# A gated delta-rule block followed by local attention: fewer filler matmuls between the recurrence and the layers, and a rebuilt prologue

### What does this kernel compute?

```python
x = x + attn_ref(layernorm(x))    # block 1: gated delta rule, H=16 heads, DK=DV=64, D=128
x = x + ffn_ref(layernorm(x))     # block 2: two layers of local attention and a GELU feed-forward

# block 1, with xn = layernorm(x)
h = silu(causal_conv4(rmsnorm(xn) * norm_in_w) + conv_b)
q, k, v = h @ q_w, h @ k_w, h @ v_w                  # q and k divided by their norms
alpha, beta = sigmoid(h @ alpha_w + alpha_b), sigmoid(h @ beta_w + beta_b)
s = s * alpha; u = k^T s; s = s + beta * k (v - u)^T; out = s^T q      # scan over the tokens
gate = sigmoid(silu(xn @ u1_w + u1_b) @ u2_w + u2_b)
y = xn + (rmsnorm(out) * head_norm_w) @ out_w * gate
y = y + (silu(rmsnorm(y) @ ff_w1) * (rmsnorm(y) @ ff_w3)) @ ff_w2
```

### Which lines change?

- Prologue: mean and variance come from `bn_stats` and `bn_aggr` per chunk of 128 tokens. Both inverse roots come from the variance: one square root with eps, and one with (1 + RMS eps) as scale and the product of both eps as bias, whose inverse is the product of the two norms. The rows for the convolution are made and turned before those for the gate, chunk by chunk; three places of filler matmuls are new; half of GpSimd's memsets start earlier; `hT` is made ahead of `g1`.
- Stage B's start: keys, queries and alpha are projected first, beta behind them, the gate last; the gate's sigmoid moves into ScalarE's first step.
- Between recurrence and layers: the fillers `5 x T` before the last `turn_y` become `T + 2 * C` (T is 512 columns, C is 128), `4 x T` behind `project` become one, and in stage C 5 become 2 and 7 become 2. ScalarE loads stage C's table at the end of stage B. The first projection of layer 0 waits for its own first group of `shifted` alone, and no longer for `x_done`.

```diff
--- before.py
+++ after.py
@@ -170,20 +170,17 @@
...
-        tsum = sb("tsum", [P, NC]); mean = sb("mean", [P, NC]); ssq = sb("ssq", [P, NC]); sd = sb("sd", [P, NC])
-        r = sb("r", [P, NC]); part = sb("part", [P, NC]); ms = sb("ms", [P, NC]); sd_ms = sb("sd_ms", [P, NC])
-        r_ms = sb("r_ms", [P, NC])
-
-        xm, sq, xn, xr = (tiles[k][:, 0:T].rearrange("p (c d) -> p c d", d=D) for k in ("qs", "al", "ka", "tot"))
+        st = sb("st", [P, NC, 6]); mv = sb("mv", [P, NC, 2]); sd = sb("sd", [P, 2, NC]); r = sb("r", [P, 2, NC])
+
+        xn, xr = (tiles[k][:, 0:T].rearrange("p (c d) -> p c d", d=D) for k in ("ka", "tot"))
...
@@ -199,21 +196,29 @@
         @block.tensor
         def _(pe):
             credit(pe, signals["tensor"])
-            def turn(bank, rows, done):
+            def turn(bank, rows, done, made=None):
                 for c in range(NC):
+                    if made is not None:
+                        pe.wait_ge(made, c + 1)
                     mm = nc.tensor.transpose(bank[:, c * C:(c + 1) * C], rows[:, c, :], ident[:, :])
                 mm.then_inc(done, 1)
+
+            def keep_busy(bank, count, n):
+
+                for _ in range(count):
+                    nc.tensor.matmul(bank[:, 0:n], ident[:, :], x[:, 0:n // C, :].rearrange("p c d -> p (c d)"), start=True, stop=True)
 
             pe.wait_ge(ident_in, 16)
             pe.wait_ge(x_in, 16)
             turn(pX, x, x_turned)
-            pe.wait_ge(normed, 1)
-            turn(pN, xn, xn_turned)
-            pe.wait_ge(scaled, 1)
-            turn(pR, xr, xr_turned)
+            keep_busy(pG, 2, C)
+            turn(pR, xr, xr_turned, scaled)
+            turn(pN, xn, xn_turned, normed)
+            keep_busy(pG, 2, C)
             pe.wait_ge(columns_in, 16)
             pe.wait_ge(xn_copy, 1)
             nc.tensor.matmul(pG[0:R, :], u1_w[:, :], xnT[:, 0, :], start=True, stop=True).then_inc(u1_mm, 1)
+            keep_busy(pN, 1, C)
 
         @block.scalar
         def _(act):
@@ -223,23 +228,20 @@
             act.wait_ge(ident_in, 16)
             for part in (0, Q):
                 nc.scalar.activation(tiles["ident64"][part:part + Q, :], ident[part:part + Q, part:part + Q], ACT.Copy)
-            act.wait_ge(centred, 1)
-            nc.scalar.activation(sq, xm, ACT.Square).then_inc(squared, 1)
+            act.wait_ge(moments, NC)
+            nc.scalar.activation(sd[:, 1, :], mv[:, :, 1], ACT.Sqrt, bias=keep["both_eps"][:, :], scale=1.0 + RMS_EPS)
+            nc.scalar.activation(sd[:, 0, :], mv[:, :, 1], ACT.Sqrt, bias=keep["ln_eps"][:, :]).then_inc(var_sqrt, 1)
             act.wait_ge(x_turned, 1)
             nc.scalar.activation(xT[:, 0, :], pX[:, :], ACT.Copy)
-            act.wait_ge(summed, 1)
-            nc.scalar.activation(sd[:, :], ssq[:, :], ACT.Sqrt, bias=keep["ln_eps"][:, :], scale=1.0 / D).then_inc(var_sqrt, 1)
-            act.wait_ge(stats, 5)
-            nc.scalar.activation(sd_ms[:, :], ms[:, :], ACT.Sqrt, bias=keep["rms_eps"][:, :], scale=1.0 / D).then_inc(ms_sqrt, 1)
             act.wait_ge(xn_turned, 1)
             nc.scalar.activation(xnT[:, 0, :], pN[:, :], ACT.Copy).then_inc(xn_copy, 1)
 
             nc.scalar.preload_act_table_set("silu_and_others")
+            act.wait_ge(conv, KCONV)
+            nc.scalar.activation(hT[:, 0, :], cv[:, :], ACT.Silu)
             act.wait_ge(columns_in, 16)
             act.wait_ge(u1_mm, 1)
             nc.scalar.activation(g1, pG[0:R, :], ACT.Silu, bias=u1_b[:, :])
-            act.wait_ge(conv, KCONV)
-            nc.scalar.activation(hT[:, 0, :], cv[:, :], ACT.Silu)
 
         @block.vector
         def _(dve):
@@ -247,31 +249,21 @@
 
             nc.vector.memset(tiles["nrm"][:], 1.0)
             dve.wait_ge(x_in, 16)
-            nc.vector.tensor_reduce(tsum[:, :], x[:, :, :], AX.X, ALU.add).then_inc(stats, 1)
-            dve.wait_ge(stats, 1)
-            nc.vector.tensor_scalar(mean[:, :], tsum[:, :], 1.0 / D, None, ALU.mult).then_inc(stats, 1)
-            dve.wait_ge(stats, 2)
-            nc.vector.tensor_tensor(xm, x[:, :, :], tokens(mean), ALU.subtract).then_inc(centred, 1)
-
+            for c in range(NC):
+                nc.vector.bn_stats(st[:, c, :], x[:, c, :]).then_inc(stats, 1)
+            for c in range(NC):
+                dve.wait_ge(stats, c + 1)
+                nc.vector.bn_aggr(mv[:, c, :], st[:, c, :]).then_inc(moments, 1)
             dve.wait_ge(columns_in, 16)
             nc.vector.tensor_scalar(taps[:, :], conv_w[:, :], norm_w[:, 0:1], None, ALU.mult).then_inc(tapped, 1)
-            dve.wait_ge(squared, 1)
-            nc.vector.tensor_reduce(ssq[:, :], sq, AX.X, ALU.add).then_inc(summed, 1)
             dve.wait_ge(var_sqrt, 1)
-            nc.vector.reciprocal(r[:, :], sd[:, :]).then_inc(stats, 1)
-
-            dve.wait_ge(stats, 3)
-            dve.wait_ge(summed, 1)
-            nc.vector.tensor_tensor(part[:, :], ssq[:, :], r[:, :], ALU.mult).then_inc(stats, 1)
-            dve.wait_ge(stats, 4)
-            nc.vector.tensor_tensor(ms[:, :], part[:, :], r[:, :], ALU.mult).then_inc(stats, 1)
-            dve.wait_ge(centred, 1)
-            nc.vector.tensor_tensor(xn, xm, tokens(r), ALU.mult).then_inc(normed, 1)
-            dve.wait_ge(ms_sqrt, 1)
-            nc.vector.reciprocal(r_ms[:, :], sd_ms[:, :]).then_inc(stats, 1)
-            dve.wait_ge(stats, 6)
-            dve.wait_ge(normed, 1)
-            nc.vector.tensor_tensor(xr, xn, tokens(r_ms), ALU.mult).then_inc(scaled, 1)
+            nc.vector.reciprocal(r[:, :, :], sd[:, :, :]).then_inc(inverse, 1)
+
+            dve.wait_ge(moments, NC)
+            dve.wait_ge(inverse, 1)
+            for i, rows, made in ((1, xr, scaled), (0, xn, normed)):
+                for c in range(NC):
+                    nc.vector.tensor_scalar(rows[:, c, :], x[:, c, :], mv[:, c, 0:1], r[:, i, c:c + 1], ALU.subtract, ALU.mult).then_inc(made, 1)
 
             dve.wait_ge(xr_turned, 1)
             dve.wait_ge(tapped, 1)
@@ -288,8 +280,9 @@
 
             for t in tiles["kq"]:
                 nc.gpsimd.memset(t[:, Q:3 * Q], 0.0)
-            pool.wait_ge(scaled, 1)
             for l in range(LEVELS):
+                if l == LEVELS // 2:
+                    pool.wait_ge(scaled, NC)
                 nc.gpsimd.memset(tiles["em"][:, 4 * l:4 * l + 4, :], 0.0)
 
 
@@ -584,6 +577,8 @@
             def step(b):
                 more = b + 1 < HP
                 level(b, 0)
+                if b == 1:
+                    pe.wait_ge(gate_done, 1)
                 if b:
                     chain_u(b, 0)
                 if more:
@@ -667,18 +662,18 @@
                     project(b - 1)
                 turn_k(b)
 
-            for c in range(NC):
-                mm = nc.tensor.matmul(beta_bank[:, c * H:(c + 1) * H], hT[:, 0, tile(c)], beta_w[:, :], start=True, stop=True)
-            mm.then_inc(beta_mm, 1)
-            nc.tensor.matmul(gate_bank, u2_w[:, :], g1, start=True, stop=True).then_inc(gate_mm, 1)
             pe.wait_ge(wts["b_in"], 16 * wts["b_loads"])
             prep_k(0)
             prep_q(0)
             prep_a(0)
+            for c in range(NC):
+                mm = nc.tensor.matmul(beta_bank[:, c * H:(c + 1) * H], hT[:, 0, tile(c)], beta_w[:, :], start=True, stop=True)
+            mm.then_inc(beta_mm, 1)
             prep_ssq(0)
             pe.wait_ge(wts["v_in"], 16 * wts["v_loads"])
             prep_v(0)
             prep_bb(0)
+            nc.tensor.matmul(gate_bank, u2_w[:, :], g1, start=True, stop=True).then_inc(gate_mm, 1)
 
             pe.wait_ge(wts["m_in"], 16 * wts["m_loads"])
             for b in range(HP):
@@ -703,11 +698,12 @@
                     project(HP - 1)
                 if s < FIRST:
                     keep_busy(2, C)
-            keep_busy(5, T)
+            keep_busy(1, T)
+            keep_busy(1, 2 * C)
             turn_y(HP)
             keep_busy(1, 2 * C)
             project(HP)
-            keep_busy(4, T)
+            keep_busy(1, T)
 
         @block.scalar
         def _(act):
@@ -810,6 +806,9 @@
                     copy_u(b, 3)
                 if more:
                     read_a(b + 1)
+                if b == 0:
+                    act.wait_ge(gate_mm, 1)
+                    nc.scalar.activation(gateT[:, 0, :], gate_bank, ACT.Sigmoid, bias=u2_b[:, :]).then_inc(gate_done, 1)
                 mask_level(b, 4)
                 if b:
                     copy_u(b, 4)
@@ -831,16 +830,14 @@
                     copy_yT(b - 1)
                 copy_k_rows(b)
 
+            square_k(0)
+            copy_k(0)
+            read_q(0)
+            read_ssq(0)
             nc.scalar.preload_act_table_set("sigmoid_and_others")
             act.wait_ge(beta_sum, 1)
             nc.scalar.activation(bs[:, :, :], bz[:, :, :], ACT.Sigmoid).then_inc(beta_sig, 1)
-            act.wait_ge(gate_mm, 1)
-            nc.scalar.activation(gateT[:, 0, :], gate_bank, ACT.Sigmoid, bias=u2_b[:, :]).then_inc(gate_done, 1)
```

(32 more changed lines are left out.)

### Where does the old version spend its time?

How to read it: one execution, slowest core, us unless ns; L and a number is a source line. 1 busy time by engine, 2 the same in 40 slices (tenths; PEclk the granted TensorE clock), 3 DMA queues, 4 the chain that set the end, 5 groups by cost and what they waited for, 6 DMA issues and landing times. The chain is left out here.

```text
span 417.0 us, 15720 instructions; the slowest of 8 cores (409.7 to 417.0 us)
## 1 busy us (share of the span) xinstructions
PE 376.6 (90%) x6814; PEld 292.6 (70%) x6814; DVE 263.3 (63%) x542; ACT 174.5 (42%) x356; POOL 160.1 (38%) x214
## 2 busy tenths in 40 slices
PE   2778989989989989899899789999999899899997
PEld 1335858868868778688687687654844589557996
DVE  4337686796886977869868763232249942996323
ACT  3542625436336345453363132114316445564424
POOL 0414857696365565473664552000007100260000
PEclk9986999999999999999999899979999999988888
DMA  6876000000000000000000000000000000000000
GB/s 164 238 221 200 5 3 3 3 4 3 5 3 6 2 5 3 3 4 3 3 5 4 3 5 2 2 1 0 2 0 2 0 2 2 0 2 2 2 2 19
DMA packets 8120, 9.73 MB, mean 23 GB/s; under 512 B 1098, under 2 KB 6644, under 8 KB 8052
## 3 DMA queue, kind: packets, MB, share of 16 engines
q1 hardware_dynamic: 8052, 8.73, 7.4%
HBM read 8.53 MB, written 0.20 MB: 21 GB/s over the span
## 5 line engine op out<-in xcount | busy, mean ns | idle before, releaser
L477 PE MATMUL b_wk<-b_td,b_em 64*64 64x64 f32 x1280 | 46.6, 222 | 5.9 <-DVE b_em L901 5.3
L724 ACT ACTIVATE b_us<-b_xo 64x128 f32<-64x128 f32 x64 | 17.3, 271 | 77.5 <-PE b_xo L420 76.7
L477 PEld LDWEIGHTS b_wk<-b_td,b_em 64*64 64x64 f32 x1280 | 41.9, 137 | 9.8 <-DVE b_em L901 7.8
L2014 POOL TENSOR_TENSOR d_qx<-d_qx,d_qc 128x1024 f32<-128x1024 f32 x6 | 16.9, 2817 | 70.6 <-DVE d_qx L1882 70.6
L1158 POOL TENSOR_TENSOR b_kr<-b_kr,b_tot 128x256 f32<-128x256 f32 x40 | 30.2, 756 | 26.4 <-PE b_lv L462 26.2
L462 PE MATMUL b_lv<-b_kq,b_kr 64*64 64x64 f32 x1536 | 37.1, 228 | 3.3 <-issue 2.2
L728 ACT ACTIVATE b_ysb<-b_wk 128x512 f32<-128x512 f32 x40 | 23.8, 594 | 38.5 <-PE b_wk L477 37.8
L494 PE MATMUL b_wk<-b_ysb,b_tT 64*64 64x64 f32 x1024 | 38.4, 221 | 0.6 <-issue 0.3
L1144 POOL TENSOR_TENSOR b_mt<-b_mt,b_em 128x192 f32<-128x192 f32 x48 | 32.6, 680 | 14.9 <-ACT b_em L737 12.5
L462 PEld LDWEIGHTS b_lv<-b_kq,b_kr 64*64 64x64 f32 x1536 | 30.7, 138 | 8.1 <-DVE b_kq L916 4.0
L494 PEld LDWEIGHTS b_wk<-b_ysb,b_tT 64*64 64x64 f32 x1024 | 34.4, 135 | 1.8 <-ACT b_ysb L728 1.1
(11 more groups left out here) (261 smaller groups left out, 880.3 us busy)
## 6 DMA issues: line engine op xcount, KB each, us to landing
w_wqkv<-in_wqkv_dram SPq DMA_DIRECT2D x2, 768.0 KB
w_ff<-in_ff_w_dram SPq DMA_DIRECT2D x3, 256.0 KB, 4.5
w_w<-in_w_dram SPq DMA_DIRECT2D x2, 341.0 KB
w_wv<-in_v_w_dram SPq DMA_DIRECT2D x1, 512.0 KB, 6.6
w_wo<-in_out_w_dram SPq DMA_DIRECT2D x1, 512.0 KB, 11.0
w_awo<-in_wo_dram SPq DMA_DIRECT2D x2, 256.0 KB
w_wqka<-in_k_w_dram SPq DMA_DIRECT2D x1, 448.0 KB, 6.8
w_wqka<-in_q_w_dram SPq DMA_DIRECT2D x1, 448.0 KB, 7.9
```

What stands on the lines that cost most here:

```text
L477: mm = nc.tensor.matmul(wk[r, h, cols(c)], em[r, e_slot(l, h), cols(c)], td[b % 2][r, h, cols(c)], start=True, stop=True)
```

### How long did it take before?

| what | value |
|---|---|
| time of three runs | 418.62, 422.76 and 424.33 us, median 422.76 us |
| the profiled execution: its own time, and its span | 418.83 us, 417.0 us |
| spans of the eight cores | 409.7 to 417.0 us |
| busy share of the span: PE, DVE, ACT, POOL | 90%, 63%, 42%, 38% |
| prologue: `x` is there, `hT` is done, stage B's first matmul | 4.01, 15.20 and 15.91 us |
| stage B: beta's matmuls (L671), gate's (L673), keys' (L522) start | 15.91, 17.69 and 19.69 us |
| stage B: both roots' sum of squares (L538) starts; `b_bk` (L974), which needs beta and the norms; first level (L462) | 24.69, 28.30 and 32.27 us |
| granted TensorE clock in 25:30, 30:35, 35:40, 40:45 us | 0.81, 0.50, 0.67, 1.00 |
| granted TensorE clock in 270:275, 275:280, 280:285 us | 0.54, 0.78, 1.00 |

### What was expected?

One chain across the engines was taken to set the end, with TensorE's filler last at four places. Terms of 11.7, 1.3 and 1.4 us sum to 14.4, giving 408.4 from 422.76; predicted 408.5 us, range 402 to 414.5.

### Faster or slower?

Run time went down by 3.6%.

The changed kernel took 406.88 us in the median of five runs (403.05 to 412.42), the kernel before 419.8 us in the same job (418.62 to 424.33). The ratio is 0.9641, with a 95% interval of 0.9579 to 0.9702: faster by 3.6%. The profiled execution took 403.05 us. In some executions, that of the profile before among them, cores of one die run at a lower granted clock and take longer (there two cores took 108.3 us for the two layers where the others took 102.6), so ratios and intervals are taken over the executions without this and need not be the quotient of the medians, and stretches are compared by medians over the cores.

A forecast was written before the change was run, and what follows sets the result against it.

The forecast's parts named there:

- the main cause: Between recurrence and layers: at four places TensorE's filler, not the chain across engines, ends last; cutting it gives 11.7 us.
- the last turn starts: Before the last turn: the shorter filler ends at about 277, so the turn starts some 2.4 us earlier.
- stage C's start: Behind the projection: with one filler left and the table load moved up, the mean of squares starts about 2.9 us earlier.
- its path to the feed-forward: In stage C: three of five fillers go, 3/5 of 4.46 us; normalised rows come just as two fillers end: 2.5 us.
- the projection comes 4.1 us sooner behind its operand: Layer 0's first projection: two fillers end before its operand is ready at 304.56, so it starts about 3.9 us earlier.
- Stage A: forecast 1.3 us: Prologue: earlier convolution, with the gate's silu now last, gives about 1.3 us.
- the convolution would start near 9.2 us: Prologue: convolution starts near 9.2 instead of 11.38 us, as the chain of small VectorE steps is shorter.
- Stage B's start: forecast 1.4 us: Stage B: gate's matmul leaves the front, for a gain of about 1.4 us.
- beta's 1.9 us and a second table switch: Stage B: both stay ahead of the keys' scaling, limiting the gain to about 1.4 us.
- The feared loss of clock: Stage C into first layer: half clock makes some 20 us of dense matmuls take up to twice as long; near 426 us.

### Why was the prediction right, and where it was not?

The time was forecast at 408.5 us and measured at 406.88, and the main cause was right. Part of that closeness is luck. The forecast took 14.4 us off 422.76, the median of three runs; over five runs the kernel before took 419.8, and the gain was 12.9 us, so a base 3.0 us too high and a gain 1.5 us too large offset each other. Inside the gain two terms were mis-sized and one was put at nothing, and these nearly cancel too.

**Main cause: matmuls that nobody reads stood in TensorE's stream ahead of work that was ready.** With only their four counts cut, the kernel before took 408.14 us instead of 419.32, and the stretch from the last recurrence output to layer 0's first projection fell from 34.34 to 23.30 us. With stage C's table load moved up and the projection's wait shortened as well, it took 406.83 us (418.43 before), and the stretch 21.64 us. With these two edits and all old fillers it took 416.4 us, and the stretch 33.03 us. The forecast for this stretch was 11.7 us, measured were 12.6. Its parts: the last turn starts 3.1 us earlier (2.4 forecast from one core, whose gap was the smallest of the eight); stage C's start and its path to the feed-forward are 2.2 + 3.6 us shorter (2.9 + 2.5 forecast); the projection comes 4.1 us sooner behind its operand (3.9). Against it, turn to `acc` takes 0.4 us more, and that is the clock: on core 0 the turn now starts at 273.69 us, while the granted clock is 0.50 until 274.6, and its three matmuls take 0.90 us; before, it started at 280.37, behind the clock's rise at 277.2, and they took 0.49.

**Stage A: forecast 1.3 us, measured 0.2.** The step that failed is that the convolution would start near 9.2 us, because the chain of small VectorE steps is shorter: it started at 10.84. Two things held it.

The first is a load. The shorter chain has its square roots at 5.76 us on the slowest core, but VectorE works in order, and the product of the taps ahead of the inverse waits for `w_columns`, which landed only then: `a_taps` ran at 7.07, the inverse at 7.21. Before, the first root was done at 8.10 and hid this wait. On 28 of the 32 cores of the four kernels with the new prologue (the changed one, and those with the middle's edits, stage A's fillers or the early weight loads taken back) the convolution starts 3.78 or 3.79 us behind `a_taps`, and stage B 8.45 to 8.47 us behind it, while `a_taps` starts anywhere from 6.0 to 7.4 us. So stage B's first matmul comes at 15.53 us in the median after the change, and at 14.7 to 15.2 in the other three. No run moved the tap product.

The second is VectorE beside GpSimd. The four normalising operations for the convolution took 1.12 us, and the same four for the gate, placed ahead of the convolution on VectorE, 2.38 us, while GpSimd's memsets ran from 8.69 to 11.81 (2.35 to 2.39 us on every core). Two of the four ended at 9.75 and 9.81, just behind a memset's end at 9.67, and two at 10.86 and 10.92, behind the next one's at 10.78. This agrees with what the Trainium skill says in "SBUF — State Buffer", section "SBUF: two separate sides", that VectorE in a mode with two ports and GpSimd lock each other out for whole instructions. No run moved the memsets alone, so this is argued from the overlap.

By these rows the wait cost about 1.4 us on this core and the memsets 1.3; that is an estimate. Behind the convolution the gate's silu now ends stage A: in the medians `hT` was done at 14.60 us instead of 15.05, but the silu ended at 15.24.

**Stage B's start: forecast 1.4 us, measured 4.0** (stage B's first matmul to the first level, 16.1 to 12.1 us in the medians). The step that failed is that beta's 1.9 us and a second table switch stay on the path. Beta's eight matmuls took 0.96 us instead of 1.86, because the clock had come up before them: alpha's pair took 1.28 us instead of 1.92. With the new fillers of stage A left out, beta's took 1.01 to 1.73 us on four of eight cores, and this stretch 13.2 us in the median. And the load of the square root's table, which stood behind alpha's sigmoid at 25.50 and was waited for before, now ran at 19.77 under beta's matmuls; one switch came onto the path and one left it. The Trainium skill, "ScalarE: Activation LUTs", section "What ACT_TABLE_LOAD costs", gives about 1283 ns for one load; the rows here show 1.28 us.

**The recurrence: put at nothing, measured 4.7 us longer in the median.** The forecast had no term for it. By the mean over the eight cores it is 3.3 us: 1.8 in the first step, 1.2 in the last chain, 0.3 between.

The first step took over 27 us on 12 of 24 cores in the three kernels that have the new prologue and the weight loads in their old place, up to 32.2 us, and on 1 of 32 cores in the four with the old prologue. With the weight loads of the later stages held back to about 50 us, it took 25.4 to 25.6 us on all eight cores, and the second step, into which the loads then fell, took 32.9 to 36.1 instead of 27.5 us. The step now starts 4.3 us earlier, while the same loads are still under way. Stretches of the slowest core after the change (columns: stretch, sum; busy us and instructions of PE, PEld, DVE, ACT, POOL; granted clock, DMA share, GB/s), and its pause (us in all, times, longest):

```profile
25.00:30.00 5.00, 4.76 (x40) 2.19 (x40) 3.50 (x7) 0.00 (x0) 1.13 (x2) 0.60 0.81 247
30.00:35.00 5.00, 4.77 (x101) 2.96 (x100) 3.78 (x6) 2.55 (x5) 2.61 (x4) 0.72 0.80 229
35.00:40.00 5.00, 4.38 (x109) 3.27 (x109) 3.67 (x6) 2.05 (x3) 4.11 (x7) 1.00 0.60 176
40.00:45.00 5.00, 3.15 (x85) 2.99 (x85) 1.71 (x3) 1.93 (x4) 3.86 (x6) 0.80 0.03 6
45.00:50.00 5.00, 5.00 (x109) 4.92 (x108) 0.65 (x2) 2.13 (x4) 0.83 (x1) 0.50 0.03 7
```

```profile
PE b_wk L487 <- issue: 2.3, 1, 2.3
```

In 40:45 TensorE is busy 3.15 of 5 us, with a pause of 2.3 us that no semaphore explains; it starts at 39.42, just as the loads end, within a row of 32 matmuls. In 45:50 the granted clock is 0.50, the lower level (1.2 GHz). That the loads make the pauses is shown by the run that moved them.

What TensorE waits for shows in the DMA records. One queue, q8, moves nothing but instructions: 54 packets of 16,384 bytes in the span, for TensorE's 13,592 matmuls and weight loads. Queues of the same core in 27:39 and in 39:42 (packets, MB, share of 16 engines):

```profile
q1 hardware_dynamic: 2400, 2.55, 72.9%
q14 instruction: 1, 0.01, 0.2%
...
q1 hardware_dynamic: 155, 0.06, 7.9%
q8 instruction: 1, 0.02, 1.9%
```

In the 12 us of heavy loads q8 moves no block. The next one starts at 39.44 and has landed at 40.35; TensorE stops at 39.42 and goes on at 41.71. Over all cores of the eight kernels measured, TensorE pauses 35 times for over 0.9 us inside a group of matmuls between the first level and 255 us. All 35 pauses lie in the step beside the loads (the first, or the second where the loads were held back), and every one ends 1.1 to 1.6 us behind the landing of such a block. So TensorE stood for want of its code, which came late while the loads ran. What held the block back, which itself took only 0.9 us, the records do not show. The Trainium skill, "Runtime: NRT & Kernel Launch", section "Instruction fetch mechanics", has the code fetched in blocks of 16 KiB by a DMA queue of its own and this cost mostly hidden. The trace agrees with the queue and the blocks; beside heavy loads the cost was not hidden, and the measurement decides.

The last chain takes about 19.5 us, or about 24.5 when the granted clock falls to 0.50 earlier (on core 7 after the change it was 0.80 in 256:260 and 0.50 from 260 to 276, on core 3 it stayed at 1.00 to 270). That was on one core before and on three after, but over all profiles on 10 of 32 cores with the old prologue and on 10 of 32 with the new one, so it is not the change's doing: the chain's mean over these cores is 21.1 us with either prologue, while the first step's, with the loads in their old place, is 25.9 us with the old prologue and 27.7 with the new one. What decides on which core the clock falls early is left open.

**The feared loss of clock, up to some 20 us, came as the 0.4 us of the turn.** From the feed-forward's first matmul to the projection's operand both kernels take 11.59 us in the median, so the dense matmuls there ran at the same speed with 2 fillers as with 5; the clock was back at 1.00 before them (on the slowest core from 278.6 us, and they start at 285.3).

So the sum of medians is -4.3 + 4.7 - 12.6 + 0.1 = -12.1 us, beside -14.4 forecast and -12.9 between the median times: the prologue gave more than forecast, and on the slowest core the recurrence took most of that back.

### What carries over to other kernels?

A filler matmul that keeps the clock up is free only while it ends before the next operand is ready: compare, in the timeline, the end of the filler with the end of the operand's last writer, and cut the difference (after the change the filler ahead of the last turn ends at 278.38 us on the slowest core, and the rows to be turned are ready at 278.41). Moving a load or a wait off a path gains nothing while a filler hides it (the shorter wait alone 0 us, with fewer fillers 0.5 us). On eight cores the slowest one sets the time, so a stage that starts earlier must be checked on all cores: what it now runs beside, here the last weight loads, can pause single cores for microseconds. And when a chain is shortened, look up what else its engine waits for in order: here a load that the longer chain had hidden then set the start of everything behind it.

### What did the runs show of the hardware that was not expected?

- TensorE's code arrives in blocks of 16,384 bytes on a DMA queue of its own. Beside weight loads of 200 to 330 GB/s a block can come so late that TensorE stops for 1 to 3.7 us in the middle of a row of independent matmuls, and goes on 1.1 to 1.6 us behind the block's landing. Behind some of these pauses the granted clock was 0.50 for 3.4 to 10.3 us; with one of them the first step took 31.9 us instead of 25.7. Shifting the loads shifts the pauses.
- Four VectorE `tensor_scalar` operations of 128x128 f32 took 1.12 us alone and 2.38 us beside GpSimd's memsets, ending just behind a memset's end each time.
- In the first 20 us the profile gives a granted clock of 1.00, yet a pair of passes over 512 columns takes 2.05 to 2.08 us, with 0.85 us from one later pass to the next, as in the filler behind the recurrence while the granted clock is 0.50; at 1.00 a pair takes about 1.10 us. The durations are the better witness there.
- The steps behind the first agree to 0.1 us on most cores (27.53, 28.6, 28.4 us for the second to fourth), so that most of the difference between cores lies in the first step and the last chain.
